# Expert gates copied over 64 rows by two loads per group in place of a TensorE spread, with the up products on four PSUM banks

## The chip, the cores and the metric

The program runs on one core of a Trainium2 chip. Its time is the device time of one execution in microseconds (us); 973.99 is the median of three runs before (973.48 to 975.29).

## The reference, cut to what matters

A batch of 128 images with 96 tokens of 64 features each goes through a tokenizer, a long convolution, a mixture of experts, an attention layer and a last layer. The change is in the mixture of experts, and in the stage before it that computes its gates.

```python
logits = tokens @ router_w.T
probs = softmax(logits)
rw, re = top_k(probs, 2)
rw = rw / rw.sum(-1)
combine = zeros((N, 8)).at[arange(N)[:, None], re].set(rw)
out = tokens
for e in range(8):
    h = gelu(tokens @ w1[e] + b1[e])
    y = h @ w2[e] + b2[e]
    out = out + combine[:, e:e + 1] * y
```

All eight experts are computed for every token, and the gate `combine[:, e]` (zero for six of the eight) multiplies the hidden values of expert e.

## The kernel before, in words

The program is a row of phases with a barrier between them: front, convolution, route, experts, attention, last layer. Each engine has its own program, written out by hand in the order in which it shall run, and the engines wait for each other on semaphores. SP issues the transfers of these phases, in order; what stands behind a waiting transfer waits too.

**Route** computes the gates in four quarters of 32 images. The DVE leaves a quarter's gates in `gates` (96 tokens by 8 x 32), PE turns them (L778), and ACT copies the turned gates, rounded to the short float32 form that a one-pass matmul takes, to `gates_high` (L691); the DVE subtracts what was lost into `gates_low` (L636). SP stores both to DRAM, 8 transfers for the high rows and 8 for the low ones per quarter (L728), so `gates_dram` has 16 rows: 8 experts twice. The stores of the third quarter stand behind the last ones of `xs`, the stores of the fourth behind those of the third, and the phase ends when all have landed (L750).

**Experts** goes over 32 groups of 4 images, 384 tokens each. Experts stand in pairs: chunk c (of 4) holds experts 2c and 2c+1, 64 features each, on 128 partitions. Every engine runs a body per step g, -2 to 35; the middle steps 6 to 29 are a loop whose trip has four bodies (`run_rings`). In body g:

- SP (L896): loads group g+2's 16 gate rows into `gate_stage` (a ring of four, L892), when group g-2 is through (`downed`); then stores the normed output of group g-4 (`xn_dram`, L901) and, after its transposed form has been copied, that one too in two halves (`xt_dram`, L906).
- PE (L977): for each chunk c the up product in two matmuls (high and low half of the weights, L920 and L922) into one of two banks `ex_up`, and the spread (L930): a matmul with the constant 0/1 matrix `sel` that copies gate row e, high plus low, over the 64 partitions of expert e, into bank `ex_gate` c. Chunks 2 and 3 wait until ACT has read the bank of chunk 0 or 1 (L918). Then, for earlier groups, the residual (L937, L939), the turn back of the sum (L962), the down product of group g-1 (L944 with the bias times gate, L950) and the turn of the normed output of group g-4 (L973).
- ACT (L1006): gelu of chunks 0 and 1 into `hidden`, the square for the norm of group g-3, gelu of chunks 2 and 3 (L1003), the copies of the sum (L1020) and of the turned output (L1025).
- DVE (L1038): sum and centre of group g-3 (L87, L92), scale of group g-4 (L118), three gate products `gated = hidden * ex_gate` (L1035), the update of `h` with group g-2 (L1055), the norm's power (L103), the fourth gate product.
- POOL (L1071): two small operations per group, variance (L109) and its power of -1/2 (L112); the DVE's power releases the first, and the second releases the DVE's scale in the next body.

```python
nc.tensor.matmul(ps_gate[c][:, 0:GT], P["sel"][:, c * 128:(c + 1) * 128], gate[r][:, :], ...)
nc.vector.tensor_tensor(cols(gated[q], c), cols(hidden, c), ps_gate[c][:, 0:GT], ALU.mult)
```

Of the kernel before, what the change touches and what calls it, by code (L numbers as in the profile page):

```python
# [161 lines left out]
def front(nc, sb, pb, sem, A, P):  # L162
# [7 lines left out]
    with ExitStack() as tmp:  # L170
# [22 lines left out]
        sel_raw = scratch("sel_raw", [2 * NE, CH * 128])  # L193
# [27 lines left out]
        for s in range(2):  # L221
# [9 lines left out]
                  (P["down_bias"][0:NE, :], A["L0_ffn_b2"]), (P["down_bias"][NE:2 * NE, :], A["L0_ffn_b2"]),  # L231
# [5 lines left out]
                  (sel_raw[:, :], A["c_sel"]), (stack_raw[:, :], A["c_stack"]), (pick_raw[:, :], A["c_pick"])]  # L237
# [5 lines left out]
        with nc.Block() as block:  # L243
# [112 lines left out]
            def _(dve):  # L356
# [35 lines left out]
                done(nc.vector.tensor_copy(P["sel"][:, :], zeros[:, :]))  # L392
                dve.wait_ge(split, count[0])
                done(nc.vector.tensor_copy(P["sel"][0:2 * NE, :], sel_raw[:, :]))
# [143 lines left out]
def route(nc, sb, pb, sem, A, P):  # L538
# [10 lines left out]
    with ExitStack() as tmp:  # L549
        def scratch(name, shape, dt=F32):  # L550
# [16 lines left out]
        gates_high, gates_low = ([scratch(f"gates_{n}{i}", [128, 2 * T], F32R) for i in range(2)]  # L567
                                 for n in ("high", "low"))
# [14 lines left out]
        gates_rested = sem("gates_rested")  # L583
# [6 lines left out]
        with nc.Block() as block:  # L590
            @block.vector
            def _(dve):
# [41 lines left out]
                def rest_gates(k):  # L634
                    dve.wait_ge(gates_copied, k + 1)
                    nc.vector.tensor_tensor(gates_low[k % 2][:, :], ps_gates[k % 2][:, 0:2 * T],  # L636
                                            gates_high[k % 2][:, :].bitcast(F32), ALU.subtract).then_inc(gates_rested, 1)

                norm_sum(nc, dve, L, group(0), 0)
                for t in range(NRG + 1):  # L640
# [8 lines left out]
                    if t >= 10 and t % PER == 2:  # L649
                        rest_gates(t // PER - 2)  # L650
# [15 lines left out]
                rest_gates(NQ - 2)  # L666
                weigh(NQ - 1)
                rest_gates(NQ - 1)

            @block.scalar  # L670
            def _(act):
# [15 lines left out]
                def copy_gates(k):  # L687
                    act.wait_ge(gates_turned, k + 1)
                    if k >= 2:
                        act.wait_ge(gates_stored[k % 2], 32 * NE * (k // 2))  # L690
                    nc.scalar.activation(gates_high[k % 2][:, :], ps_gates[k % 2][:, 0:2 * T],  # L691
                                         ACT.Copy).then_inc(gates_copied, 1)
# [23 lines left out]
            def _(sp):  # L716
# [8 lines left out]
                def store_rows(k, part, row):  # L725
                    for i in range(2):
                        for e in range(4):
                            sp.dma_start(P["gates"][row + i * 4 + e, k * QB * T:(k + 1) * QB * T].rearrange(  # L728
                                "(b t) -> b t", t=T),
# [982 lines left out]
def _constants():  # L1712
# [17 lines left out]
    for e in range(NE):  # L1730
        sel[:, e, e // 2, e % 2, :] = 1.0
# [26 lines left out]
```

## Time and profile before

| what | before |
|---|---|
| median of three runs | 973.99 us |
| the profiled execution | 971.56 us, its span 969.8 us |
| busy share of the span | PE 85%, DVE 64%, PE's weight loads 62%, ACT 45%, POOL 23% |
| experts, first to last up product (L920) | 260.8 to 412.5 us of the span |
| spread matmuls (L930) | 128, median 337 ns |
| gate products (L1035) | 128, median 554 ns |
| landing of a gate load (L892) | 1.7 us median |

The profile is one execution. A line of a timeline has the start in us from the span's start, the duration, the engine, the source line, the operation, out<-in, and in brackets how long the engine was idle before and who ended that. PEld are PE's weight loads, SPq is SP's queue: its durations are those of issuing a transfer, not of moving the bytes. Matmuls overlap, so that the step from one start to the next says what one costs, and not its duration.

### The profile page before, as it was taken

To read this page: it belongs to the slowest core of one execution; us is meant where nothing else is said; L and a number is where in the kernel's file an instruction comes from. 1 tells how busy PE (TensorE), PEld (TensorE's weight loads), DVE (VectorE), ACT (ScalarE), POOL (GpSimd) and SP (SyncE) were. 2 spreads that over 40 slices of the span, in tenths; PEclk is the share of its full clock that TensorE was granted. 3 is DMA by queue.
4 is the path that set the end of the run, shared out by engine and by line. 5 is a ranking of instruction groups with operands and counts; after the bars stand their busy time and mean duration, and the time that the engine had idled before them with its cause. 6 is when DMAs were issued, how large, how long until landed. Compare 5 with 4: busy or idle time off the path is not lost. (4 is left out here: it accounts for less than half of the span.)

```text
span 969.8 us, 19716 instructions
## 1 busy us (share of the span) xinstructions
PE 820.0 (85%) x5584; PEld 600.5 (62%) x5584; DVE 618.1 (64%) x1495; ACT 436.1 (45%) x976; POOL 219.9 (23%) x321
## 2 busy tenths in 40 slices
PE   6993164665499999949999999999996999999996
PEld 6651164655377777724454454454545889999996
DVE  1128878886278887833555555555554777777776
ACT  0003402221256666625555556556554555555553
POOL 4105815542012222210111111111111112112122
PEclk9997575555699999979999999999997999999999
DMA  9738102333001111122122122221210011111111
GB/s 170 130 83 153 25 1 53 79 76 76 17 24 44 45 45 44 45 74 74 55 69 67 54 73 62 60 71 55 69 38 17 21 29 32 25 32 24 32 24 33
DMA packets 125175, 53.31 MB, mean 55 GB/s; under 512 B 108273, under 2 KB 123653, under 8 KB 125142
## 3 DMA queue, kind: packets, MB, share of 16 engines
q1 hardware_dynamic: 117396, 50.71, 22.6%
q10 hardware_dynamic: 7234, 2.18, 1.4%
q8 instruction: 17, 0.28, 0.1%
q0 software_dynamic: 512, 0.02, 0.0%
q14 instruction: 16, 0.13, 0.0%
HBM read 31.06 MB, written 15.52 MB: 48 GB/s over the span
## 5 line engine op out<-in xcount | busy, mean ns | idle before, releaser
L109 POOL TENSOR_TENSOR ln_variance<-ln_power,norm_consts 96x4 f32<-96x4 f32 (+2 forms) x88 | 32.0, 363 | 480.6 <-DVE ln_power L103 480.6
L112 POOL TENSOR_TENSOR ln_rstd<-ln_variance,norm_consts 96x4 f32<-96x4 f32 (+2 forms) x88 | 128.7, 1462 | 6.9
L1250 ACT ACTIVATE attn<-at_scores 96x768 f32<-96x768 f32 x128 | 96.4, 802 | 37.8 <-PE at_scores L1174 37.8
L1174 PE MATMUL at_scores<-xm,x_scored 64*96 64x384 f32 x512 | 99.4, 507 | 3.4 <-issue 2.7
L1288 DVE COPY xm<-at_xm 128x384 f32<-128x384 f32 x64 | 35.7, 558 | 101.2 <-PE at_xm L1160 101.2
L98 ACT ACTIVATE ln_square<-ln_centred 96x256 f32<-96x256 f32 (+2 forms) x88 | 44.8, 509 | 115.3 <-DVE ln_centred L92 115.3
L1181 PE MATMUL at_ax<-attn,x_tokens 96*64 96x384 f32 x512 | 95.3, 493 | 0.0
L1035 DVE TENSOR_TENSOR gated<-hidden,ex_gate 128x384 f32<-128x384 f32 x128 | 69.2, 551 | 40.1 <-ACT hidden L1003 23.7
L1292 DVE COPY attn_x<-at_ax 128x384 f32<-128x384 f32 x128 | 70.8, 555 | 34.6 <-PE at_ax L1181 31.2
L1456 PE MATMUL la_y<-down_low,hidden_high 128*128 128x256 f32 (+1 forms) x384 | 83.0, 297 | 0.0
L1456 PE MATMUL la_y<-down_high,hidden_high 128*128 128x256 f32 (+1 forms) x384 | 78.1, 285 | 1.2 <-DVE chosen_output L1600 0.8
L1456 PE MATMUL la_y<-down_high,hidden_low 128*128 128x256 f32 (+1 forms) x384 | 77.8, 284 | 0.0
L1003 ACT ACTIVATE hidden<-ex_up,up_bias 128x384 f32<-128x384 f32 x128 | 69.5, 580 | 8.1 <-PE ex_up L922 5.8
L1600 DVE TENSOR_REDUCE chosen_output<-la_y 128x64 f32<-128x512 f32 x96 | 66.2, 690 | 7.0 <-DMA out<-chosen_output 2.6
L1174 PEld LDWEIGHTS at_scores<-xm,x_scored 64*96 64x96 f32 x512 | 37.9, 160 | 48.5 <-issue 43.6
L1456 PEld LDWEIGHTS la_y<-down_high,hidden_high 128*128 128x128 f32 x384 | 61.7, 190 | 2.2 <-DVE chosen_output L1600 1.1
L1160 PE MATMUL at_xm<-x_projected,score 64*128 64x384 f32 x256 | 53.9, 498 | 7.3 <-DMA x_projected<-xt_dram 6.6
L1456 PEld LDWEIGHTS la_y<-down_high,hidden_low 128*128 128x128 f32 x384 | 59.8, 190 | 0.0
L1456 PEld LDWEIGHTS la_y<-down_low,hidden_high 128*128 128x128 f32 x384 | 59.4, 192 | 0.0
L1181 PEld LDWEIGHTS at_ax<-attn,x_tokens 96*64 96x64 f32 x512 | 31.0, 136 | 44.7 <-ACT attn L1250 17.8
L1524 ACT ACTIVATE marks<-logits_now,largest_logit 128x8 fp32r<-128x8 f32 x96 | 28.9, 301 | 56.5 <-DVE largest_logit L1589 56.5
L920 PE MATMUL ex_up<-xs,up_high 128*128 (+1 forms) x128 | 49.3, 385 | 1.3
(158 smaller groups left out, 1691.5 us busy)
## 6 DMA issues: line engine op xcount, KB each, us to landing
x_projected<-xt_dram SPq DMA_DIRECT2D x64, 96.0 KB, 2.4
x_scored<-xt_dram SPq DMA_DIRECT2D x64, 96.0 KB, 2.4
image<-in_x SPq DMA_DIRECT2D x8, 441.0 KB
xs<-ln_high SPq DMA_DIRECT2D x32, 96.0 KB, 2.3
xs<-ln_low SPq DMA_DIRECT2D x32, 96.0 KB, 2.3
xn_dram<-ln_out SPq DMA_DIRECT2D x32, 96.0 KB, 1.7
xt_dram<-ln_turned SPq DMA_DIRECT2D x64, 48.0 KB, 2.0
x_tokens<-xn_dram SPq DMA_DIRECT2D x32, 96.0 KB, 2.0
```

The costliest lines, as they stand in the source:

```text
L98: nc.scalar.activation(L.square[q][:, :], L.centred[q][:, :], ACT.Square).then_inc(L.squared, 1)
L112: nc.gpsimd.tensor_tensor(L.rstd[q][:, :], L.variance[q][:, :], consts[0][:, 0:L.nb], ALU.pow).then_inc(L.rstd_ready, 1)
L920: nc.tensor.matmul(ps_up[c % 2][:, 0:GT], P["up_high"][:, c * 128:(c + 1) * 128], x, start=True, stop=False)
L1003: nc.scalar.activation(cols(hidden, c), ps_up[c % 2][:, 0:GT], ACT.Gelu, bias=P["up_bias"][:, c:c + 1]).then_inc(activated, 1)
L1035: nc.vector.tensor_tensor(cols(gated[q], c), cols(hidden, c), ps_gate[c][:, 0:GT], ALU.mult).then_inc(gated_ready, 1)
L1160: last = nc.tensor.matmul(ps_m[:, bank(s)], P["score"][side(s), k * 128:(k + 1) * 128], xp[q][side(s), :], start=True, stop=True)
L1174: last = nc.tensor.matmul(ps_s[b % 2][0:T, bank(s)], x[q][side(s), b * T:(b + 1) * T], mv, start=True, stop=True)
L1181: last = nc.tensor.matmul(ps_x[BANK_OF[b]][side(s), 0:CH * T], xt[q][:, b * D:(b + 1) * D], attn[b][:, s * CH * T:(s + 1) * CH * T], start ...
L1250: nc.scalar.activation(attn[b][:, :].rearrange("p (s n) -> p s n", s=2), ps_s[b % 2][0:T, :].rearrange("p (s n) -> p s n", s=2)[:, :, 0:CH ...
L1292: nc.vector.tensor_copy(ax[q][:, b * CH * T:(b + 1) * CH * T], ps_x[BANK_OF[b]][:, 0:CH * T]).then_inc(kept, 1)
L1456: last = nc.tensor.matmul(ps_y[t][:, 2 * a:2 * a + b - a], h[q][:, tokens], w[:, c * WIDE + a:c * WIDE + b], start=(i == 0), stop=False, s ...
L1600: nc.vector.tensor_reduce(halves(y[q][:, t * D:(t + 1) * D], 2), ps_y[t][:, :].rearrange("p (s n) -> p s n", s=2)[:, :, 0:256].rearrange(" ...
```

## The change

The gates stay float32 and are stored once, 8 rows instead of 16. In experts each group's gate rows are loaded three times: once as 8 rows for the bias product, and twice into a tile `gate_wide` (128 partitions by 4 x 384, a ring of four), where one load fills the 64 partitions of the even experts and the other those of the odd ones. Such a load has a source pattern of step 0 over the partitions, so that the same four rows are read for each of 64 partitions: 64 x 4 pieces of 1536 bytes, 393,216 bytes. The spread matmuls go, the gate products read `gate_wide`, and the four banks that held the spread gates take the up products, one each, so that the wait for ACT within a group goes. The matrix `sel`, its load and its two casts go as well.

```diff
-        gates_high, gates_low = ([scratch(f"gates_{n}{i}", [128, 2 * T], F32R) for i in range(2)]
-                                 for n in ("high", "low"))
+        turned_gates = [scratch(f"turned_gates{i}", [128, 2 * T]) for i in range(2)]
...
-                def store_gates(k):
-                    sp.wait_ge(gates_copied, k + 1)
-                    store_rows(k, gates_high, 0)
-                    sp.wait_ge(gates_rested, k + 1)
-                    store_rows(k, gates_low, NE)
+                def store_gates(k):
+                    sp.wait_ge(gates_copied, k + 1)
+                    for i in range(2):
+                        for e in range(4):
+                            sp.dma_start(P["gates"][i * 4 + e, k * QB * T:(k + 1) * QB * T].rearrange(
+                                "(b t) -> b t", t=T), turned_gates[k % 2][e * QB:(e + 1) * QB, i * T:(i + 1) * T]
                                 ).then_inc(gates_stored[k % 2], 16)
...
-        gate = [scratch(f"gate_stage{i}", [128, GT], F32R) for i in range(RING)]
+        gate = [scratch(f"gate_stage{i}", [128, GT]) for i in range(RING)]
+        wide = [scratch(f"gate_wide{i}", [128, CH * GT]) for i in range(RING)]
...
-        ps_up = [pb(f"ex_up{i}", [128, 512]) for i in range(2)]
-        ps_gate = [pb(f"ex_gate{i}", [128, 512]) for i in range(CH)]
+        ps_up = [pb(f"ex_up{i}", [128, 512]) for i in range(CH)]
...
+                by_chunk = P["gates"].rearrange("(k s) n -> s k n", s=2)
+
                 def load(g, r, edge):
                     if at_least(edge, -2, RING):
                         sp.wait_ge(downed, g - (RING - 1))
-                    sp.dma_start(gate[r][0:2 * NE, :].bitcast(F32), P["gates"][:, bass.ds(g * GT, GT)]
-                                 ).then_inc(gate_loaded[r], 16)
+                    sp.dma_start(gate[r][0:NE, :], P["gates"][:, bass.ds(g * GT, GT)]).then_inc(gate_loaded[r], 16)
+                    for s in range(2):
+                        sp.dma_start(wide[r][side(s), :].rearrange("p (k n) -> p k n", k=CH),
+                                     by_chunk[s][:, bass.ds(g * GT, GT)].unsqueeze(0).to_broadcast([D, CH, GT])
+                                     ).then_inc(wide_loaded[r], 16)
...
                 def up(g, c, edge):
-                    if at_least(edge, 0, 1) or c >= 2:
-                        pe.wait_ge(activated, g * CH + (c - 1))
+                    if at_least(edge, 0, 1):
+                        pe.wait_ge(activated, (g - 1) * CH + (c + 1))
...
-                def spread(g, r, c, edge):
-                    if c == 0:
-                        pe.wait_ge(gate_loaded[r], loads_of(g, r))
-                    if at_least(edge, 0, 1):
-                        pe.wait_ge(gated_ready, (g - 1) * CH + (c + 1))
-                    nc.tensor.matmul(ps_gate[c][:, 0:GT], P["sel"][:, c * 128:(c + 1) * 128], gate[r][:, :],
-                                     start=True, stop=True).then_inc(gate_spread, 1)
...
                     dve.wait_ge(activated, g * CH + (c + 1))
-                    dve.wait_ge(gate_spread, g * CH + (c + 1))
+                    if c == 0:
+                        dve.wait_ge(wide_loaded[r], loads_of(g, r, 2))
...
-                    nc.vector.tensor_tensor(cols(gated[q], c), cols(hidden, c), ps_gate[c][:, 0:GT],
+                    nc.vector.tensor_tensor(cols(gated[q], c), cols(hidden, c), cols(wide[r], c),
                                             ALU.mult).then_inc(gated_ready, 1)
```

On PE, one body of the experts' loop was, from its first up product to its residual:

```order
L920 MATMUL ex_up<-xs,up_high 128x384
L922 MATMUL ex_up<-xs,up_low 128x384
L930 MATMUL ex_gate<-gate_stage,sel 128x384
...
L937 MATMUL ex_down<-xs,stack_ident 128x192
L939 MATMUL ex_down<-xs,stack_ident 64x192
L962 MATMUL ex_misc<-ident,expert_sum 96x128 x2
```

and is now:

```order
L904 MATMUL ex_up<-xs,up_high 128x384
L906 MATMUL ex_up<-xs,up_low 128x384
...
L913 MATMUL ex_down<-xs,stack_ident 128x192
L915 MATMUL ex_down<-xs,stack_ident 64x192
L938 MATMUL ex_misc<-ident,expert_sum 96x128 x2
```

The two up matmuls come four times in both; the spread behind each pair is gone, so a body has 8 matmuls there instead of 12, and the rest of the body keeps its order.

On SP, one body of the same loop was (ISA and REGISTER_ALU are waits and addresses):

```order
L892 ISA
L892 DMA gate_stage<-gates_dram 16x384
L900 REGISTER_ALU
L901 ISA
L901 DMA xn_dram<-ln_out 96x256
L906 ISA
L906 DMA xt_dram<-ln_turned 64x2x96
L906 ISA
L906 DMA xt_dram<-ln_turned 64x2x96
```

and is now:

```order
L873 ISA
L873 DMA gate_stage<-gates_dram 8x384
L875 DMA gate_wide<-gates_dram 64x4x384
L875 ISA
L875 DMA gate_wide<-gates_dram 64x4x384
L884 REGISTER_ALU
L885 ISA
L885 DMA xn_dram<-ln_out 96x256
L890 ISA
L890 DMA xt_dram<-ln_turned 64x2x96
L890 ISA
L890 DMA xt_dram<-ln_turned 64x2x96
```

The two wide loads stand ahead of the three stores of the same body.

At the end of route SP had, behind its last stores of `xs`:

```order
L728 DMA gates_dram<-gates_high 32x96 x8
L728 DMA gates_dram<-gates_low 32x96 x8
```

twice over (third and fourth quarter), and has now:

```order
L714 DMA gates_dram<-turned_gates 32x96 x16
```

Of the 32 issues of these two quarters 16 are left.

## Rows read from the trace of the kernel before

**Rows 1.** Windows of 20 us: length, busy (count) PE, PEld, DVE, ACT, POOL; clock, DMA, GB/s

```profile
320.00:340.00 20.00, 19.79 (x160) 15.82 (x156) 16.10 (x38) 12.29 (x28) 4.80 (x8) 1.00 0.18 45
```

**Rows 2.** Timeline, PE, one body of experts and the start of the next

```profile
326.53 0.42 PE L920 MATMUL ex_up<-xs,up_high 128*128 x1
...
326.79 0.34 PE L922 MATMUL ex_up<-xs,up_low 128*128 x1
...
326.97 0.34 PE L930 MATMUL ex_gate<-gate_stage,sel 128*128 128x384 f32 x1
...
327.88 0.19 PEld L920 LDWEIGHTS ex_up<-xs,up_high 128*128 128x128 f32 x1 [0.37 <-ACT hidden L1003]
...
331.48 0.42 PE L920 MATMUL ex_up<-xs,up_high 128*128 x1
```

**Rows 3.** Timeline, DVE and POOL, the same stretch

```profile
329.23 0.56 DVE L1035 TENSOR_TENSOR gated<-hidden,ex_gate 128x384 f32<-128x384 f32 x1 [0.26 <-PE ex_gate L930]
...
329.77 0.42 DVE L1055 TENSOR_TENSOR h<-h,ex_misc 96x256 f32 x1
...
330.11 0.41 DVE L103 TENSOR_REDUCE ln_power<-ln_square 96x4 f32<-96x256 f32 x1
330.44 0.54 DVE L1035 TENSOR_TENSOR gated<-hidden,ex_gate 128x384 f32<-128x384 f32 x1
330.60 0.20 POOL L109 TENSOR_TENSOR ln_variance<-ln_power,norm_consts 96x4 f32<-96x4 f32 x1 [3.69 <-DVE ln_power L103]
330.87 1.00 POOL L112 TENSOR_TENSOR ln_rstd<-ln_variance,norm_consts 96x4 f32<-96x4 f32 x1
...
331.34 0.42 DVE L92 SCALAR_TENSOR_TENSOR ln_centred<-ln_total,h 96x256 f32<-96x256 f32 x1
...
332.01 0.42 DVE L118 SCALAR_TENSOR_TENSOR ln_out<-ln_centred,ln_rstd 96x256 f32<-96x256 f32 x1 [0.24 <-POOL ln_rstd L112]
```

**Rows 4.** Tile hidden, one line: a DVE product with both inputs in SBUF

```profile
L1576 DVE TENSOR_TENSOR hidden_low<-hidden,hidden_high x64: 547/552/560, 741.8 to 953.9; 128x384 fp32r<-128x384 f32 x64
```

**Rows 5.** Timeline, attention: POOL's variance beside a DVE operation with two SBUF inputs

```profile
467.48 0.41 DVE L148 TENSOR_TENSOR ln_pair<-ln_out,ln_pair 96x256 fp32r<-96x256 f32 x1
...
467.63 0.31 POOL L109 TENSOR_TENSOR ln_variance<-ln_power,norm_consts 96x4 f32<-96x4 f32 x1 [7.48 <-DVE ln_power L103]
```

**Rows 6.** Timeline, SP's queue, one body of experts

```profile
332.34 1.53 SPq L906 DMA_DIRECT2D xt_dram<-ln_turned  x2
334.15 0.35 SPq L892 DMA_DIRECT2D gate_stage<-gates_dram  x1
334.76 0.33 SPq L901 DMA_DIRECT2D xn_dram<-ln_out  x1
```

**Rows 7.** Line L721, issue of a 64x4x96 transfer: ns min/median/max

```profile
L721 SPq DMA_DIRECT2D xs<-ln_high x32: 590/617/823, 157.4 to 233.7; - x32
```

**Rows 8.** DMA, 319.8 to 339.6 (four bodies): packets, MB, share of 16 engines

```profile
q1 hardware_dynamic: 1728, 0.89, 18.0%
```

**Rows 9.** DMA, 428.5 to 432.6 (x_projected loads, 64 partitions of 1536 B)

```profile
q1 hardware_dynamic: 321, 0.40, 33.1%
```

**Rows 10.** DMA, 78.7 to 81.3 (a load of h into 64 partitions): rate in 40 slices

```profile
GB/s 0 0 16 106 158 221 228 224 224 248 201 205 173 150 177 181 189 181 209 236 276 272 291 288 291 295 272 291 276 280 284 256 278 240 215 223 207 165 152 140
```

**Rows 11.** DMA, 84 to 90 (hankel and h loads, many rows read again and again)

```profile
DMA packets 3671, 1.14 MB, mean 189 GB/s; under 512 B 3671, under 2 KB 3671, under 8 KB 3671
```

**Rows 12.** Timeline, end of route and start of experts: SP's stores and ACT's last copy

```profile
235.70 3.82 SPq L728 DMA_DIRECT2D gates_dram<-gates_high  x8
...
245.20 0.33 ACT L691 ACTIVATE gates_high<-route_gates 128x192 fp32r<-128x192 f32 x1 [3.46 <-PE route_gates L778]
...
246.76 3.67 SPq L728 DMA_DIRECT2D gates_dram<-gates_high  x8
250.47 3.67 SPq L728 DMA_DIRECT2D gates_dram<-gates_low  x8
...
255.68 1.50 POOL L1069 MEMSET gate_stage<- 128x384 f32 x4 [26.59 <-POOLq L590]
```

More of the change, by code:

```diff
@@ L865, in experts @@
         upped = sem("ex_upped")
-        gate_spread = sem("ex_gate_spread")
+        wide_loaded = [sem(f"ex_gate_wide{i}") for i in range(RING)]
         activated = sem("ex_activated")
@@ L942, in down @@
                 def down(g, r, edge):
+                    pe.wait_ge(gate_loaded[r], loads_of(g, r, 1))
                     for s in range(2):
-                        nc.tensor.matmul(ps_down[side(s), 0:GH], P["down_bias"][:, :],
-                                         of_half(gate[r][:, :].bitcast(F32), s), start=False, stop=False,
+                        nc.tensor.matmul(ps_down[side(s), 0:GH], P["down_bias"][:, :], of_half(gate[r][:, :], s), start=False, stop=False,
                                          skip_group_check=True)
@@ L981, in body @@
                             up(g, c, edge)
-                            spread(g, r, c, edge)
                     if within(edge, 1):
@@ L1002, in hidden_chunk @@
                         act.wait_ge(gated_ready, n - 3)
-                    nc.scalar.activation(cols(hidden, c), ps_up[c % 2][:, 0:GT], ACT.Gelu,
+                    nc.scalar.activation(cols(hidden, c), ps_up[c][:, 0:GT], ACT.Gelu,
                                          bias=P["up_bias"][:, c:c + 1]).then_inc(activated, 1)
@@ L1049, in body @@
                     if main:
-                        gate_chunk(g, q, 0, edge)
-                        gate_chunk(g, q, 1, edge)
-                        gate_chunk(g, q, 2, edge)
+                        gate_chunk(g, r, 0, edge)
+                        gate_chunk(g, r, 1, edge)
+                        gate_chunk(g, r, 2, edge)
                     if within(edge, 2):
@@ L1648, in program @@
     tok_dram = nc.dram_tensor("tok_dram", (B, TI, D), F32, kind="Internal").ap()
-    gates_dram = nc.dram_tensor("gates_dram", (2 * NE, B * T), F32, kind="Internal").ap()
+    gates_dram = nc.dram_tensor("gates_dram", (NE, B * T), F32, kind="Internal").ap()
     xt_dram = nc.dram_tensor("xt_dram", (D, B * T), F32, kind="Internal").ap()
@@ L1728, in _constants @@
         cols[:, r, m, :] = filt[c].T
-    sel = np.zeros((2, NE, CH, 2, D))
-    for e in range(NE):
-        sel[:, e, e // 2, e % 2, :] = 1.0
     pick = NEVER * np.stack([np.eye(NE), np.triu(np.ones((NE, NE)), 1)])
@@ L1734, in _constants @@
     return {"c_rows": rows.astype(f), "c_cols": cols.reshape(IMG, -1).astype(f), "c_ident": np.eye(128, dtype=f),
-            "c_rank": np.tile(NE - np.arange(NE, dtype=f), (T, 1)), "c_stack": np.tile(np.eye(D, 2 * D, D, dtype=f), (2, 1)), "c_sel": sel.reshape(2 * NE, CH * 128).astype(f),
+            "c_rank": np.tile(NE - np.arange(NE, dtype=f), (T, 1)), "c_stack": np.tile(np.eye(D, 2 * D, D, dtype=f), (2, 1)),
             "c_pick": pick.reshape(2 * NE, NE).astype(f)}
```

43 lines of the change are left out of this document (13 added, 30 removed).

## The prediction

> **What bounds the kernel now.** I read the windows first, to see which engine fills the experts' phase. In 20 us of its loop PE is busy 19.79, DVE 16.10, ACT 12.29 and POOL 4.80, at a granted clock of 1.00, and the DMA engines have a share of 0.18 [rows 1]. PE sets the pace there. Then PE's timeline: one body lasts from 326.53 to 331.48, 4.95 us [rows 2]. In it the matmuls of 384 columns follow each other at 0.18 us (326.79 to 326.97), and PE's weight load of chunk 2 sits 0.37 us until ACT has read the first bank. The DVE's timeline shows who is next: the DVE waits for the spread before a product (0.26) and for POOL before the scale (0.24) [rows 3], so it isn't far behind PE. SP's queue shows how much of a body goes into issuing [rows 6]. Last, the end of route: ACT copies the last gates by 245.53, SP begins their stores only at 246.76, since it is still issuing those of the quarter before, and issues until 254.14; the next phase starts at 255.68 [rows 12].
>
> **The change part by part.** All sums are made against the profiled execution (971.56 us); the median of the runs is 973.99, 2.43 more, and takes the same difference.
>
> *Route.* Per quarter 8 of 16 stores go, and the subtraction on the DVE. The third quarter's eight stores end at 239.52 (235.70 + 3.82) and nothing stands behind them [rows 12], so that SP is free when the last copy is done. It starts at about 245.6 and needs 3.67 for eight issues: 249.3 in place of 254.14, **-4.9 us**. Nothing else runs in that time that could take the place. The removed subtraction lies on the DVE ahead of the last gates and can give some 0.3 more, which I leave out.
>
> *Front.* Two casts and two small loads go. The phase ends with ACT's copies of the tokens and not with the DVE, so I cost them at nothing; without that cover they would give less than 1 us.
>
> *PE in experts.* Four spreads at 0.18 are 0.72, and the wait of 0.37 goes with the four banks: 4.95 - 1.09 = **3.86 us** for a body that never waits [rows 2]. This is no longer the bound.
>
> *DVE in experts.* The products keep their cost: a DVE product of the same shape with both inputs in SBUF has a median of 552 ns [rows 4], as one from PSUM lasts 540 to 560 [rows 3]. A body that never waits for PE or ACT is a ring of starts: three products at 0.54 (329.23 to 329.77), 1.62; update to power 0.34; power to scale 1.90 (330.11 to 332.01), which goes through POOL and not through the DVE's own work; scale to the next product 0.34, taken from update to power, which are operations of the same size [rows 3]. That is 4.20.
>
> Here the change adds a wait that nobody wrote. The fourth product now has both inputs in SBUF, and it starts at 330.44, ahead of POOL's variance at 330.60 [rows 3]. In attention the trace has that meeting: beside a DVE operation with two SBUF inputs that ran until 467.89 the variance took 0.31 until 467.94 [rows 5], and not 0.20. So POOL gets through 0.05 after the DVE's end. In experts that is 330.98 + 0.05 = 331.03 in place of 330.80, 0.23 later, and the scale with it. Bounds: 0 if a product of this kind doesn't hold POOL up, 0.23 as in rows 5; and if POOL's second operation, then starting at 331.10, meets the centre too (two SBUF inputs, 331.34 to 331.76), it would end some 0.7 later, a ring of 4.9. Before, it had started 0.47 ahead of the centre and both kept their usual durations [rows 3]; it still starts 0.24 ahead, so I take 0.23: **4.43 us**.
>
> *SP in experts.* Queue time of a body now: two stores 1.53, gap 0.28, gate load and gap 0.61, store 0.33 [rows 6], 2.75, and some 0.2 for the next wait. The two wide loads come on top. The nearest row is a transfer of the same 64 x 4 pieces, 0.617 to issue [rows 7]; with gaps of 0.03 and 0.2 that is 1.47: **4.4 us**, as much as the DVE. Bounds: 0.35 for an issue like the gate load's (3.9 in all) and 0.82 as the longest of rows 7 (4.8).
>
> *DMA in experts.* The old traffic costs 0.18 x 19.8 / 4 = 0.89 us of all 16 engines per body [rows 8]. The x_projected loads are of the new loads' kind (64 partitions, 1536 bytes each, from DRAM): 256 pieces took 0.331 x 4.1 = 1.36 us of all engines [rows 9]; the 512 of a body take 2.71, together **3.60 us**. The other bound is the rate of a busy stretch that reads the same DRAM rows again and again, 189 GB/s [rows 11]: 786,432 bytes take 4.16, together 5.05. I take the first, since size and direction are the same, and a load into 64 partitions ran at 270 to 295 GB/s for nearly a microsecond [rows 10].
>
> The Trainium skill speaks against these loads: its page SBUF — State Buffer, section "Door 1: The DMA port swizzle (why `[64,N]` ≈ `[32,N]`)", says that 64 partitions reach only half of the ports (196 GB/s measured at 1 MiB) and that two transfers to the two halves serialize. By that the two loads would take an estimated 4.0 us per body and the ring would be 4.9, not 4.45. The row with 295 GB/s into 64 partitions is above that rate, so I follow the rows, and keep the rule in the second rival.
>
> *Sum.* DVE 4.43 and SP 4.4 stand side by side; I put the body at **4.45**. From body 4 to the last up product are 27 bodies: 27 x 0.50 = **-13.5**. Bodies 1 to 3, which have no norm yet, lose PE's 1.09 each as long as the loads keep up: **-3.0** (bounds -4 and 0). The first group's wide tile is due about 6 us after the phase's start, and two loads issued behind the clearing of the ring (1.50 [rows 12]) land at about that time: **+0.5** (0 to 1.5). Together -4.9 - 13.5 - 3.0 + 0.5 = -20.9, so 950.7 for the profiled execution and 973.99 - 20.9 = **953.1** for the median.
>
> What is late next: PE, with 3.86 of 4.45, waits before its last turn for the DVE's update; the loads are issued two bodies ahead of use, and their 2.7 us fit in.
>
> **The rivals.**
> 1. *The products don't hold POOL up, and SP issues a little faster.* The ring is DVE's 4.20 or SP's 4.3: 27 x 0.65 = 17.6, total -25.0, **949.0**. For it: the fourth product's meeting with POOL is short. Against: rows 5.
> 2. *A second wait takes the gain.* Issues of the wide loads at the long end (4.8 per body), POOL's second operation caught by the centre (4.9), or loads at 200 GB/s, which is about the mean of the slices of the one load into 64 partitions [rows 10] (786,432 bytes in 3.93, body 4.82). Bodies of 4.6 to 4.9 save 9.5 to 1.4, total -17 to -8, **957 to 966**. For it: three resources end within 0.1 of each other and then meet. Against: none of the three is shown by a row of this shape. The page named above would put it at the slow end, at 4.9.
> 3. *Slower: the two wide loads bound the body.* All 64 partitions read the same four rows of DRAM at once. The loop loses what route gained when a body lasts over 4.95 + 4.9/27 = 5.13, that is, when the two loads take over 4.24 us, below 186 GB/s. At the low slices of rows 10, about 150, they take 5.24, a body 6.13: 27 x 1.18 = +31.9, and four more in the first bodies, in all +31, **1005**. For it: slices of 140 to 180 GB/s while the engines were busy [rows 10] and 189 over a whole stretch [rows 11]. Against: those were pieces of 256 and 384 bytes, and here they have 1536.
> 4. *The change hardly does anything*: bodies of 5.05 as at 189 GB/s give +2.7 against -4.9, **971 to 973**.
>
> **How the numbers follow.** The forecast (bodies of 4.35 to 4.55, 950 to 957) has 0.50, rival 1 0.13, rival 2 0.26, rival 3 0.08, rival 4 0.03. A measurement of this kernel can tell about 0.2%, 1.9 us. Faster by more: 0.50 + 0.13 + 0.26 = 0.89; within: 0.03; slower: 0.08. The range 946 to 966 holds the forecast and the first two rivals with the bounds of the small terms.
>
> **What would show it.** Right: experts' up products 4.4 to 4.5 us apart from group to group; POOL's variance in experts at 0.42 to 0.45 and not 0.20; PE idle before its turn of the output, released by the DVE's update; a DMA share near 0.8 in the loop; SP's last gate store issued by about 249.5. Wrong: variance still 0.20 (rival 1); the DVE waiting before the first product of a group for `gate_wide` (rival 2 or 3 by the length of the body); a granted clock under 1.00 in experts, which this sum doesn't hold: PE now rests 0.6 of 4.45 us per body.

## The result, and the profile after

The kernel after takes **982.2 us** (median of 6 runs, 979.5 to 985.1) where the kernel before took 973.7 beside it: a ratio of 1.0086, 95% interval 1.0061 to 1.0111, slower by 0.9%. The prediction was 953.1 and faster. The profiled execution (979.86 us, span 978.1) lies 2.4 below the median, as that of before did.

The page's slices show the place. DMA was 0.1 to 0.2 in experts and now stands at 9 in six slices (24.5 us each), at 181 to 198 GB/s:

```profile
PEclk9997575555799999978999999999997999999998
DMA  9738102333599999932222222222210111111111
GB/s 167 128 83 151 24 1 59 72 71 69 118 185 192 198 185 194 181 85 63 60 73 61 60 72 57 64 70 55 68 36 17 26 25 32 24 32 24 32 24 33
```

The same window as [rows 1] (length, busy and count of PE, PEld, DVE, ACT, POOL; clock, DMA share, GB/s): of what this view lists only the DMA engines are full (SP's queue, which it doesn't list, comes below). PE fell from 19.79 to 16.42, the DVE from 16.10 to 14.83:

```profile
320.00:340.00 20.00, 16.42 (x136) 13.47 (x136) 14.83 (x37) 11.62 (x28) 5.79 (x8) 1.00 0.99 199
```

The DVE's timeline answers [rows 3]. The wait of 0.24 for POOL before the scale (L118) has become one for the store of `ln_out`, 1.66 and 1.14 in these two bodies:

```profile
331.32 0.42 DVE L92 SCALAR_TENSOR_TENSOR ln_centred<-ln_total,h 96x256 f32<-96x256 f32 x1
333.41 0.42 DVE L118 SCALAR_TENSOR_TENSOR ln_out<-ln_centred,ln_rstd 96x256 f32<-96x256 f32 x1 [1.66 <-DMA xn_dram<-ln_out]
333.75 1.49 DVE L1012 TENSOR_TENSOR gated<-hidden,gate_wide 128x384 f32<-128x384 f32 x3
...
338.29 0.42 DVE L118 SCALAR_TENSOR_TENSOR ln_out<-ln_centred,ln_rstd 96x256 f32<-96x256 f32 x1 [1.14 <-DMA xn_dram<-ln_out]
```

The page's list of transfers (KB each, median us from issue to landing) shows why: that store is queued on SP behind wide loads that take 8.2 us, and lands after 7.6 us. With two tiles `ln_out`, the DVE waits for it two bodies later:

```profile
gate_wide<-gates_dram SPq DMA_DIRECT2D x64, 384.0 KB, 8.2
...
xn_dram<-ln_out SPq DMA_DIRECT2D x32, 96.0 KB, 7.6
```

PE's first up product of group 4 and that of group 31, 27 bodies apart: (414.61 - 273.22) / 27 = 5.24 us a body, forecast 4.45, before 4.95.

```profile
273.22 0.44 PE L904 MATMUL ex_up<-xs,up_high 128*128 128x384 f32 x1
```

```profile
414.61 0.42 PE L904 MATMUL ex_up<-xs,up_high 128*128 128x384 f32 x1
```

For all kernels below I use one simpler measure, ACT's copies of the sum (32, with first and last start), over 31 bodies. Of the kernel before, 150.5 / 31 = 4.85:

```profile
L1020 ACT ACTIVATE expert_sum<-ex_down x32: 331/331/333, 267.9 to 418.4; 128x192 f32<-128x192 f32 x32
```

Of the kernel after, 158.4 / 31 = 5.11. It begins 3.7 earlier and ends 4.2 later:

```profile
L995 ACT ACTIVATE expert_sum<-ex_down x32: 317/330/331, 264.2 to 422.6; 128x192 f32<-128x192 f32 x32
```

The spans differ by 8.3, so 4.1 lie behind the last sum: 1.5 until the first row sum of the attention phase (L87, 452.82 before and 458.55 after), 1.7 in the last layer, whose code is unchanged, and the rest in between and at the end.

### The profile page after: what moved, and what is told of

The parts are those of the page before. It is cut to its first block and busy times, and to the rows that moved or that the text cites. A ratio compares the mean times of both kernels' runs of the same rounds, so it can differ in the third digit from the quotient of the medians.

```text
span 978.1 us, 19405 instructions
## 1 busy us (share of the span) xinstructions
PE 800.5 (82%) x5456; PEld 586.5 (60%) x5456; DVE 608.7 (62%) x1489; ACT 431.9 (44%) x976; POOL 227.1 (23%) x321
## 5 line engine op out<-in xcount | busy, mean ns | idle before, releaser
L109 POOL TENSOR_TENSOR ln_variance<-ln_power,norm_consts 96x4 f32<-96x4 f32 (+2 forms) x88 | 39.2, 445 | 484.5 <-DVE ln_power L103 484.5
L1158 PE MATMUL at_ax<-attn,x_tokens 96*64 96x384 f32 x512 | 95.3, 493 | 0.0
L1012 DVE TENSOR_TENSOR gated<-hidden,gate_wide 128x384 f32<-128x384 f32 x128 | 64.9, 548 | 22.0 <-DMA gate_wide<-gates_dram 20.3
L978 ACT ACTIVATE hidden<-ex_up,up_bias 128x384 f32<-128x384 f32 x128 | 66.6, 574 | 18.7 <-PE ex_up L906 11.6
L118 DVE SCALAR_TENSOR_TENSOR ln_out<-ln_centred,ln_rstd 96x256 f32<-96x256 f32 (+1 forms) x80 | 37.8, 473 | 46.1 <-DMA xn_dram<-ln_out 37.2
```

The source lines that it names most:

```text
L109: nc.gpsimd.tensor_tensor(L.variance[q][:, :], L.power[q][:, :], consts[1][:, 0:L.nb], ALU.add).then_inc(L.variance_ready, 1)
L978: nc.scalar.activation(cols(hidden, c), ps_up[c][:, 0:GT], ACT.Gelu, bias=P["up_bias"][:, c:c + 1]).then_inc(activated, 1)
L1158: last = nc.tensor.matmul(ps_x[BANK_OF[b]][side(s), 0:CH * T], xt[q][:, b * D:(b + 1) * D], attn[b][:, s * CH * T:(s + 1) * CH * T], start ...
```

## The experiments

"Body" is that measure, the us column a median; the interval is that of the ratio to the kernel before on the same chip.

| kernel | us | interval | first, last sum | body |
|---|---|---|---|---|
| no_wide | 953.1 | 0.978-0.981 | 263.6, 395.9 | 4.27 |
| two_by_128 | 971.1 | 0.997-1.000 | 264.5, 417.8 | 4.95 |
| own_rows | 960.4 | 0.985-0.988 | 262.8, 404.4 | 4.57 |
| deep_xn | 973.4 | 1.000-1.002 | 264.7, 420.9 | 5.04 |
| ports_deep | 968.8 | 0.993-0.996 | 263.7, 415.9 | 4.91 |
| own_deep | 954.8 | 0.979-0.982 | 263.0, 402.8 | 4.51 |
| own_ports_deep | 944.0 | 0.968-0.971 | 261.6, 390.0 | 4.14 |
| same_deep | 958.4 | 0.982-0.985 | 261.0, 403.4 | 4.59 |
| far_deep2 | 975.5 | 1.000-1.005 | 264.2, 422.5 | 5.11 |
| step16_deep2 | 1013.9 | 1.039-1.044 | 263.3, 459.1 | 6.32 |
| spaced_deep2 | 968.6 | 0.993-0.997 | 264.0, 414.1 | 4.84 |
| joined_deep | 963.2 | 0.987-0.990 | 263.9, 409.1 | 4.68 |
| pad4k_deep | 967.5 | 0.993-0.996 | 262.1, 412.0 | 4.84 |
| pad1536_deep | 956.2 | 0.981-0.984 | 260.9, 402.3 | 4.56 |
| pad1536 | 961.8 | 0.987-0.990 | 261.0, 402.6 | 4.57 |
| mixed_deep | 953.9 | 0.977-0.980 | 265.6, 400.9 | 4.36 |
| one_load_deep | 1318.6 | 1.353-1.357 | 276.3, 764.3 | 15.74 |
| interleaved_deep | 945.9 | 0.971-0.974 | 263.1, 391.5 | 4.14 |

### Is it the loads?

**no_wide:**

```diff
-                    for s in range(2):
+                    for s in range(2) if edge is not None and g < RING else ():
                         sp.dma_start(wide[r][side(s), :]...
```

> The two wide loads are issued for groups 0 to 3 alone; later groups multiply by the gates of those four (the output isn't the reference's). Everything else stays: queue order, products, norm. Theory (the wide loads bound the loop): a body falls from 5.24 us to 4.3 to 4.5, 27 x 0.8 = 22 us off, about 958 to 962. Rival A (the DVE and POOL ring is longer than worked out, the products with both inputs in SBUF hold POOL up twice): bodies stay at 4.9 or more, 972 or above. Rival B (SP's issues bound the body): without two issues of 0.6 the ring is the DVE's, so this run gives 4.3 to 4.5 too and tells nothing against it; the next runs do.

Measured 953.1, body 4.27. That the time equals the forecast is chance: the forecast had a body of 4.45. Rival A falls. Rival B doesn't, since the issues went with the loads.

### Destination, source or queue?

**two_by_128:**

```diff
-                        sp.dma_start(wide[r][side(s), :]... by_chunk[s][:, ds(g * GT, GT)] ... [D, CH, GT]
+                        sp.dma_start(wide[r][:, 2*s*GT:2*(s+1)*GT]... by_chunk[s][0:2, ds(g * GT, GT)] ... [128, 2, GT]
```

> As many bytes, pieces (1536 bytes each) and issues as the kernel after, but each load goes to all 128 partitions and half the columns, where it went to 64 partitions and all columns; some gates are those of the neighbouring expert (the output isn't the reference's). Theory (64 partitions reach only part of the ways into SBUF, as the Trainium skill's page SBUF - State Buffer says): the loads' rate rises from 215 GB/s to well above 250 where they run alone, their landing falls from 8.2 us to under 5, a body comes to 4.5 or less, about 960. Rival C (64 partitions reading the same four DRAM rows set the rate): nothing changes, 980 within 3, since two rows are read 128 times. Rival D (the order in SP's queue alone): nothing changes. Rival B (SP's issues): nothing changes.

**own_rows:**

```diff
-  by_chunk[s][:, bass.ds(g * GT, GT)].unsqueeze(0).to_broadcast([D, CH, GT])
+  own[s][:, :, bass.ds(g * 16, GT)]        # own = tok_dram as (s p k n), 2 x 64 x 4 x 1024
```

> The same two loads into 64 partitions each, of the same pieces, but every partition reads four pieces of DRAM of its own (tokens of an earlier phase in place of gates; the output isn't the reference's). Theory (destination sets the rate): nothing changes, 980 within 3, about 215 GB/s where the loads run alone. Rival C (rereading the same rows): rate above 250 GB/s and bodies of 4.5 or less, about 960.

**deep_xn:**

```diff
-        xn = [scratch(f"ln3_out{i}", [T, GB * D]) for i in range(2)]
+        xn = [scratch(f"ln3_out{i}", [T, GB * D]) for i in range(RING)]
-                            dve.wait_ge(xn_stored[q], nth_of_parity(g - 6, q) * 16)
+                            dve.wait_ge(xn_stored[r], loads_of(g, r, 1) - 32)
```

> Four tiles ln3_out in place of two, so that the DVE's scale waits for the store of the group four before and not two before; the loop begins at body 10 in place of 6. Nothing is left out. Rival D (the wide loads are fast enough, but the xn store stands behind them in SP's queue): the scale's wait of 1.5 us a body goes and the body comes to 4.5, about 960. Theory (the loads bound the loop): the wait for the store goes, the DVE waits for gate_wide at the first product in its place, the body gains 0.1 to 0.3 at most, 973 to 979.

Neither destination nor source alone gave what its theory expected. The source helped most (5.11 to 4.57), the destination a little (4.95), the queue hardly (5.04; of deep_xn's gain in time most lies behind experts, see the end). deep_xn went as the theory of the loads had it: the DVE's wait for the store is gone, and a wait for the loads stands in its place. This line is from its list of waits from 300 to 380 (us in total, times, longest):

```profile
DVE gated L1013 <- DMA gate_wide<-gates_dram: 7.7, 9, 2.4
```

So the wait that the profile of after names was where the shortage came out, and not what made it.

### The four cases, with the store out of the way

The edits are those above, put together; own_ports_deep reads `own` into 128 partitions.

> two_by_128 and deep_xn together: loads to 128 partitions, and four tiles ln_out (part of the gates are the neighbour's). In two_by_128 the DMA share of the loop was 0.84 at 196 GB/s and the scale still waited for the xn store; in deep_xn the share was 0.94 at 194 GB/s and that wait was gone. Theory 2 (two separate limits: the packets of 64 partitions that read the same rows cost 0.12 us each where those of rows 9 cost 0.085, and the store stands behind the loads; either alone holds the body at 4.95 to 5.05): together they free the loop, body 4.3 to 4.6, 954 to 962. Rival C (rereading the same DRAM rows sets the rate, the destination matters little): share above 0.9 and body 4.8 to 5.0, 968 to 973.

> own_rows and deep_xn together: 64 partitions, each piece from a place of its own in DRAM (tokens in place of gates), four tiles ln_out. Theory (into 64 partitions the engines can't go above about 215 GB/s, 985 KB a body): share stays at 0.94 or more, body 4.5 to 4.6 as in own_rows, 957 to 961. Rival D (in own_rows only the store behind the loads was left): body 4.3 to 4.4, 953 to 956.

> 128 partitions, each piece from a place of its own, four tiles ln_out (tokens in place of gates). With own_deep, ports_deep and deep_xn it makes the four cases of destination and source with the store out of the way. Theory (destination and source both cost): the packets are the cheapest of the four, 0.08 us or less, share below 0.75, body 4.3, 952 to 956. If the destination doesn't matter: share and time as own_deep.

Bodies: gates 5.04 into 64 partitions and 4.91 into 128; own pieces 4.51 and 4.14. Theory 2 fell, since ports_deep stayed at 4.91. With own pieces the destination makes 0.37. From 300 to 380, own_deep has the engines at 95.3%:

```profile
DMA packets 16448, 17.12 MB, mean 214 GB/s; under 512 B 5869, under 2 KB 16446, under 8 KB 16446
...
q1 hardware_dynamic: 16446, 17.09, 95.3%
```

own_ports_deep moves more bytes at 77.4%, and the DVE waits for nothing but POOL:

```profile
DMA packets 18223, 18.91 MB, mean 236 GB/s; under 512 B 6535, under 2 KB 18222, under 8 KB 18222
...
q1 hardware_dynamic: 18222, 18.89, 77.4%
```

How dear the destination is can be read best at the start of experts, from 256 to 260, where several loads are queued. Into 64 partitions own_deep ran at 216 GB/s there, and own_ports_deep into 128 at 340, both with full engines (packets overlap a little, hence shares over 100%):

```profile
DMA packets 605, 0.86 MB, mean 216 GB/s; under 512 B 43, under 2 KB 605, under 8 KB 605
...
q1 hardware_dynamic: 605, 0.86, 109.5%
```

```profile
DMA packets 948, 1.36 MB, mean 340 GB/s; under 512 B 63, under 2 KB 948, under 8 KB 948
...
q1 hardware_dynamic: 948, 1.36, 101.2%
```

The 0.37 of the loop doesn't show that price alone. The issues are as many, but not as long: SP needs 1.40 us for own_deep's two wide loads and 0.98 for own_ports_deep's. In own_deep SP's queue is about as full as the engines, as it is in pad1536 below, where the lines stand. No run takes issues from SP and leaves the bytes, so which of the two holds such a loop at 4.5 to 4.6 isn't shown.

### What is it about the source?

"Own pieces" changed four things: the sharing of addresses, their distance, the step from group to group, and the tensor that is read.

**same_deep:**

```diff
-  own[s][:, :, bass.ds(g * 16, GT)]
+  own[s][0, :, bass.ds(g * 16, GT)].unsqueeze(0).to_broadcast([D, CH, GT])
```

> own_deep with one thing changed: all 64 partitions of a load read the four pieces of one partition, as the gates are read in the kernel after, but from the place in DRAM that own_deep read from (tokens in place of gates). Theory 3 (that the pieces of one load are the same addresses is what makes the packets dear): body 5.0 as in deep_xn, 970 to 975. Rival E (where the gates lie, or that the four rows stand 98,304 bytes apart, is what is dear): body 4.5 as in own_deep, 953 to 957.

Measured 4.59: **that 64 partitions read the same addresses costs next to nothing** (0.08 against own_deep), and my Theory 3 fell. Left were the layout, the step and the tensor's place.

**far_deep2** reads `tok_dram` as `(k s n)` with the gates' distances, **step16_deep2** the gates at `g * 16`, **spaced_deep2** stores the gates as `(s g k x)` with x = 1024 floats, of which 384 are used.

> same_deep with the pieces laid out as the gates are: the four pieces of a load 98,304 bytes apart, the two loads 49,152 apart, 1536 bytes on from group to group; still in the tokens' place in DRAM (the output isn't the reference's). Rival E1 (the layout of the rows is what is dear): body 5.0 as in deep_xn, 970 to 975. Rival E2 (the gates' own place in DRAM, or what else uses it): body 4.6 as in same_deep, 956 to 960.

> deep_xn with one thing changed: from group to group the wide loads move on by 64 bytes and not 1536, as in own_deep and same_deep, so that successive groups read nearly the same bytes; rows of the gates as they lie (later groups get the first groups' gates). If it is the rows' distance of 98,304 bytes or the gates' place: body 5.0, 970 to 975. If new DRAM addresses in each group are what is dear: body 4.6, 956 to 960.

> The whole computation: deep_xn with the gates stored so that the four pieces of a load lie 4096 bytes apart, as in same_deep (groups 16,384 bytes apart, the two loads 524,288). If the rows' distance is what is dear: body 4.5 to 4.7, 955 to 963, faster than the kernel before. If new addresses in each group, or the gates' place: body 5.0, 970 to 975.

far_deep2 has same_deep's tensor and the gates' layout, and a body of 5.11 (deep_xn 5.04). So it isn't the place. step16_deep2 went the other way than either theory had it, 6.32: where the step of 64 bytes kept the reads of all groups at one spot of each far row, it was worse, while same_deep with that step and pieces 4096 bytes apart was fast. spaced_deep2, with its pieces 4096 bytes apart, came out at 4.84, neither fast nor slow. Its packets are cheap: the engines are at 79.6% from 300 to 380, where deep_xn has 93.8% for the same bytes, within 1%. But with the gates stored this way the small load of the eight gate rows takes SP 0.75 us to issue and not 0.29, the profile shows no wait of SP's in this stretch, and in the loop a gate load comes every 4.9 to 5.4 us (the 4.84 holds the shorter first bodies too). So I take SP's queue to set the pace there, though no run shortens its issues, and the 4.84 for no evidence against the distance. One body of it, to the next gate load:

```profile
330.08 0.75 SPq L876 DMA_DIRECT2D gate_stage<-gates_dram  x1
330.92 1.50 SPq L878 DMA_DIRECT2D gate_wide<-gates_dram  x2
332.69 0.38 SPq L888 DMA_DIRECT2D xn_dram<-ln_out  x1
333.25 1.51 SPq L893 DMA_DIRECT2D xt_dram<-ln_turned  x2
335.04 0.75 SPq L876 DMA_DIRECT2D gate_stage<-gates_dram  x1
```

All this points to the distance of 98,304 bytes. The last edit is one number, the length of a row, and moves nothing but the places of the gates in DRAM:

```diff
-    gates_dram = nc.dram_tensor("gates_dram", (NE, B * T), F32, kind="Internal").ap()
+    gates_dram = nc.dram_tensor("gates_dram", (NE, B * T + 384), F32, kind="Internal").ap()
```

(+ 1024 in pad4k_deep.)

> The whole computation: deep_xn with one number changed, each row of gates in DRAM is 4096 bytes longer, so that the four pieces of a load lie 106,496 bytes apart in place of 98,304. If the round distance is what is dear: body towards 4.6 as in same_deep, 957 to 963. If it is that few addresses far apart are read by all partitions, whatever the distance: body 5.0, 970 to 975. The Trainium skill, page DMA: Bandwidth & Descriptors, section Latency and other measured facts, has a row on the pitch of rows in HBM by which 4 KiB more bring the full rate back where the pitch is a large power of two; here the pitch is three times one.

> The same with rows 1536 bytes longer, the pieces of a load 101,376 bytes apart. If the round distance is what is dear and any odd distance mends it: as pad4k_deep. If only the place of a piece within some kilobytes counts: between the two. If the distance doesn't matter: 970 to 975.

> The kernel after with one number changed: rows of gates in DRAM are 1536 bytes longer; two tiles ln_out as it has. If the distance of the rows is the main cost of the change: most of the loss goes, body 4.5 to 4.7, 958 to 966, faster than the kernel before. If the store behind the loads were the main cost: body 4.9 or more, 972 or above.

**384 unused floats per row bring deep_xn from 5.04 to 4.56, and the kernel after itself from 982.2 to 961.8.** pad1536 from 300 to 380:

```profile
DMA packets 16569, 17.28 MB, mean 216 GB/s; under 512 B 5869, under 2 KB 16569, under 8 KB 16569
...
q1 hardware_dynamic: 16569, 17.28, 98.3%
```

The kernel after moved 195 GB/s there. SP's queue is full as well in pad1536. From 300 to 380 the profile shows no wait of SP's, its gaps are 0.38 at most, but for 0.66 to 0.71 at each turn of the loop, and the steps from gate load to gate load repeat from trip to trip, 4.60 on average:

```profile
330.34 0.29 SPq L873 DMA_DIRECT2D gate_stage<-gates_dram  x1
330.73 1.49 SPq L875 DMA_DIRECT2D gate_wide<-gates_dram  x2
332.42 0.45 SPq L885 DMA_DIRECT2D xn_dram<-ln_out  x1
333.05 1.49 SPq L890 DMA_DIRECT2D xt_dram<-ln_turned  x2
334.74 0.33 SPq L873 DMA_DIRECT2D gate_stage<-gates_dram  x1
```

Since pad1536 issues the same transfers as the kernel after, SP's issues are not what made the 5.11. Of the 11% between them one half is shorter packets (0.936 x 1280 / 15113 = 79 ns of an engine for the mean packet, now 76), the other fewer idle engines (93.6 and 98.3%). This is the kernel after:

```profile
DMA packets 15115, 15.60 MB, mean 195 GB/s; under 512 B 5489, under 2 KB 15113, under 8 KB 15113
...
q1 hardware_dynamic: 15113, 15.57, 93.6%
```

The start of experts shows the distance best. From 256 to 260, with loads queued, the kernel after has the engines at 67.5% and moves 138 GB/s; padded it is 210, with the engines full:

```profile
DMA packets 389, 0.55 MB, mean 138 GB/s; under 512 B 31, under 2 KB 389, under 8 KB 389
...
q1 hardware_dynamic: 389, 0.55, 67.5%
```

```profile
DMA packets 588, 0.84 MB, mean 210 GB/s; under 512 B 40, under 2 KB 588, under 8 KB 588
...
q1 hardware_dynamic: 588, 0.84, 109.7%
```

It comes and goes: from 262 to 270 the kernel after reaches 215 GB/s with the same rows.

The Trainium skill has such an effect in its page DMA: Bandwidth & Descriptors, section "Latency and other measured facts": where the rows of a tile, one per partition, lie large powers of two apart in HBM, the copy slows down; +4 KiB restored the full rate there and +192 bytes did not. These runs agree that distance matters and padding helps, here with four rows three times 32 KiB apart that all partitions read; they differ in the dose, since 4 KiB more per row gave 4.84 and 1.5 KiB more 4.56. Once padded, the deeper ring of `ln_out` is worth nothing in the loop (4.57 without, 4.56 with).

### Versions that go further

**joined_deep** stores the gates as two rows `(s g k n)`, so that a partition's four pieces are one of 6144 bytes; two loads of 64 partitions.

> The whole computation: gates in DRAM by group, so that a partition's four pieces lie side by side and come as one piece of 6144 bytes; two loads of 64 partitions, four tiles ln_out. Only 128 packets a body in place of 512, the same bytes and the same addresses for 64 partitions. Theory 3: the rate stays at about 195 GB/s, body 4.9 to 5.1, 968 to 975. If a packet's fixed share is what is dear (1536 bytes in 0.12 us): the rate rises towards the 214 of own_deep or above, body 4.5 or less, 955 or less.

4.68: neither expectation; better than the old layout, not better than the padding. As in spaced_deep2 the small load takes SP 0.75, a gate load comes every 4.7 to 5.2 us, and the engines are at 83.6%: by the same reading SP's queue is the bound, and the run tells little of the price of a packet.

**one_load_deep** has that layout and one load of `[2, D, CH * GT]`.

> The whole computation: gates lie in DRAM as two rows of all even and all odd experts, group by group, so that one load per group brings 6144 bytes to each of 128 partitions, with four tiles ln_out; SP issues one wide load a body and not two. Theory 2: the body comes to the ring of DVE and POOL, 4.3 to 4.5, as with the loads left out (4.27 there), 953 to 960, faster than the kernel before. Rival C (all partitions reading the same DRAM rows set the rate): body 4.8 to 5.0, 968 to 973.

1318.6, which nobody expected. DMA of one load from 310 to 320:

```profile
DMA packets 92, 0.52 MB, mean 52 GB/s; under 512 B 4, under 2 KB 8, under 8 KB 92
...
q1 hardware_dynamic: 92, 0.52, 12.7%
```

12.7% is about 2 of 16 engines, and the load's outermost count is 2. The Trainium skill says so in its page DMA: Bandwidth & Descriptors, section "Rules for kernel authors" (an outermost count below 16 confines a transfer to that many engines), and here it is seen; the run tells nothing of rival C.

**mixed_deep**, made from the kernel before: chunks 0 and 1 by wide loads, chunks 2 and 3 by PE's spread; four up banks, two gate banks; 12 stored rows.

> The whole computation: the gates of experts 0 to 3 come by two wide loads of half the size, those of experts 4 to 7 by two matmuls from high and low rows as in the kernel before; four up banks and two gate banks, twelve rows stored per quarter, four tiles ln_out. DMA per body 393 KB + 200 KB at 195 GB/s is 3.0 us and no longer the bound; PE 4.95 - 0.36 - 0.37 = 4.2 us; the DVE ring 4.2. Theory 3: body 4.2 to 4.4, route 2 us shorter, 950 to 958, faster than the kernel before. If the bytes weren't the limit but the wait behind them, or if PE and DVE hold each other up: body 4.6 or more, 962 or above.

953.9, as theory 3 had it; since it halves the bytes, it tells nothing of their price.

**interleaved_deep** lets the two experts of a chunk alternate over the partitions, so that the load's outermost count is 64:

```diff
+  sp.dma_start(wide[r][:, :], P["gates"][:, ds(g * CH * GT, CH * GT)].unsqueeze(0).to_broadcast([D, 2, CH * GT]))
-  both(P["up_high"][:, :], P["up_low"][:, :], up[:, :])
+  turned = lambda t, order: t[:, :].rearrange(f"p ({order}) -> p k f s", k=CH, s=2)
+  both(turned(P["up_high"], "k f s"), turned(P["up_low"], "k f s"), turned(up, "k s f"))
```

> The whole computation: joined_deep with the hidden rows of a chunk's two experts alternating over the 128 partitions (weights and biases reordered in the front), so that one load per group, cut into 64 parts, brings 6144 bytes to each of the 128 partitions; four tiles ln_out. In joined_deep, with two loads into 64 partitions, the body was 4.68. Theory (destination, layout and the store behind the loads are three costs that add): with all three mended the body is 4.15 to 4.4, as with pieces of their own into 128 partitions (4.14), 944 to 954, at least level with mixed_deep (953.9). If the two rows that all partitions read still set the rate: body 4.6 or more, 960 or above.

**945.9 us, 2.6 to 2.9% faster than the kernel before**, body 4.14 as with own pieces into 128 partitions, though each row is read by 64 of them, and with one wide issue of 0.64 on SP in place of two. DMA from 300 to 380:

```profile
DMA packets 10128, 18.67 MB, mean 233 GB/s; under 512 B 5832, under 2 KB 7704, under 8 KB 10126
...
q1 hardware_dynamic: 10126, 18.65, 71.5%
```

## Why the prediction was wrong, point by point

- **The failed step is the DMA term**: "the 512 of a body take 2.71, together 3.60 us", and so loads that "fit in". From 262 to 270 the wide loads run all but alone:

```profile
DMA packets 1196, 1.72 MB, mean 215 GB/s; under 512 B 85, under 2 KB 1195, under 8 KB 1195
...
q1 hardware_dynamic: 1195, 1.71, 107.9%
```

  A packet took 1.079 x 8 x 16 / 1195 = 0.116 us of an engine, where rows 9 gave 0.331 x 4.1 x 16 / 256 = 0.085. 512 of them take 3.70, with the old traffic's 0.89 that is 4.59. Rows 9 had the same piece, direction and 64 partitions, but in a stretch with the engines at a third, and another layout of addresses. A price per packet taken there didn't hold where the engines are full. In the loop of the kernel after they were busy 0.936 x 5.11 = 4.78 us of a body, so that the wide loads took 4.78 - 0.89 = 3.89 and not 2.71; in pad1536 they were busy 0.983 x 4.57 = 4.49, which leaves 3.60 for the wide loads alone. If the old traffic kept its 0.89, full engines into 64 partitions made 0.89 of the error, and the distance of the rows 0.29 more, with engines idle for 6.4% and not 1.7%. The loads did not fit in, and the DVE waited for the store behind them.
- **The rule that was set aside.** I followed a peak of 295 GB/s in [rows 10] against the page SBUF — State Buffer of the Trainium skill, section "Door 1: The DMA port swizzle (why `[64,N]` ≈ `[32,N]`)". Less than a microsecond at 256 to 295, in a row whose mean is 208, is no rate for a loop. The start of experts bears the rule out, 216 GB/s into 64 partitions against 340 into 128. The page's 196 GB/s is below the 210 to 221 measured there (pad1536 and same_deep); its table gives about 218 as the limit of large transfers. Its body of 4.9 came nearer than mine in part by luck: at 210 to 221 the two loads take 3.56 to 3.74 and the body, with the old traffic's 0.89, 4.45 to 4.63, and the distance of the rows, which the rule doesn't have, is the rest.
- **Rival 3** had the right mechanism with its reason wrong: not "read the same four rows at once" (same_deep, interleaved_deep), but how far apart those rows lie, and the 64 partitions. Its point of decision, 5.13, held: 5.24, and slower.
- **DVE ring 4.20 + 0.23**: the 0.23 was right (POOL's variance 0.44 to 0.45, power to scale 2.12 in own_ports_deep, forecast 2.13), the products were oversized: starts 0.47 apart and not 0.54, so 4.19 between two loop turns. This is how it stood there:

```profile
342.66 1.49 DVE L1013 TENSOR_TENSOR gated<-hidden,gate_wide 128x384 f32<-128x384 f32 x3
344.06 0.41 DVE L1033 TENSOR_TENSOR h<-h,ex_misc 96x256 f32 x1
344.39 0.41 DVE L103 TENSOR_REDUCE ln_power<-ln_square 96x4 f32<-96x256 f32 x1
...
346.51 0.42 DVE L118 SCALAR_TENSOR_TENSOR ln_out<-ln_centred,ln_rstd 96x256 f32<-96x256 f32 x1 [0.46 <-POOL ln_rstd L112]
346.85 1.52 DVE L1013 TENSOR_TENSOR gated<-hidden,gate_wide 128x384 f32<-128x384 f32 x3
```

- **SP 4.4**: near. In pad1536 the two wide issues and the gap behind them take 1.69 (forecast 1.47) and SP's body 4.60, of which 0.1 is the loop's turn, which the sum left out. In the kernel after the dearer loads hid it.
- **Route -4.9**: right. SP's sixteen stores end at 249.12 (249.3 forecast):

```profile
235.97 13.15 SPq L714 DMA_DIRECT2D gates_dram<-turned_gates  x16
```

- **First bodies -3.0 + 0.5**: wrong by 3.5. The first tile landed late, 11.0 us after the phase's start at 250.67 where the first product had come after 6.3. The loads of four groups were issued one behind the other and shared the engines, and from 256 to 260 they ran at 138 GB/s where pad1536 had 210; there the first product came 8.6 after the phase's start. This is the kernel after:

```profile
261.64 1.97 DVE L1012 TENSOR_TENSOR gated<-hidden,gate_wide 128x384 f32<-128x384 f32 x4 [17.11 <-DMA gate_wide<-gates_dram]
```

- **The clock**, named as outside the sum, stood at 0.96 of full speed from 300 to 380 and at 1.00 in pad1536. It was at the lower level (0.50) from 306.5 to 309.5 and from 368 to 371, after PE had waited 1.35 and 2.10 for the DVE; after a wait of 1.92 at 320 it stayed at 1.00. In the stretch at 1.00, from 320 to 340, PE had 3.6 of 20 us to spare and a body still took 5.0 (five scales, L118, from 318.24 to 338.29), so I take the clock for a follower; no run holds it fixed.
- **The sum.** Of the 29 us between forecast and result, 27 x 0.79 = 21 are the loop, 3.5 the start, and 4.1 lie behind experts, which the sum took as unchanged.

**Open** stay four things. Why rows 98,304 bytes apart are slow: the runs show that the distance matters, not by what mechanism, nor why 1.5 KiB of padding beats 4 KiB (4.56 and 4.84, with the same transfers on SP). Why step16_deep2 is so slow. What lies behind experts: the last layer, with unchanged code, took 217.8 us before, 219.5 after and 216.5 in deep_xn, and pad1536 and pad1536_deep, with equal loops, differ by 5.6 us. Of the 8.8 us that deep_xn gains on the kernel after, the loop holds 2.2. And whether SP's queue or the DMA engines hold the padded loop at 4.6.

## What to carry to other kernels

Moving a spread from TensorE to DMA turns a small matmul into bytes. Price them by a stretch with full engines and the same destination, never by a row in which the engines are idle most of the time, and add up the issuing queue as well: it can be full without any wait showing. When loads are slow, change one thing about the addresses first: 384 unused floats per row gave back 20 us. A wait for a store may be the loads ahead of it in the queue.

## What the runs showed of the hardware

- A load's rows 98,304 bytes apart: 195 GB/s in the loop and 138 from 256 to 260; 98,304 + 2 x 1536 = 101,376 apart: 216 and 210 GB/s, with only the rows' length changed.
- Into 64 partitions queued loads ran at 210 to 221 GB/s with the engines full, into 128 at 340. The loops took 211 to 216 (64 partitions: own_rows, own_deep, same_deep, pad1536; SP's queue about full too) and 233 to 236 (128, with a quarter of the engines to spare).
- SP took 1.40 to 1.50 us to issue two loads of 64 x 4 pieces, 0.98 for two of 128 x 2, and 0.75 in place of 0.29 for the small load of eight gate rows once it was addressed as 4 x 2 rows.
- 64 partitions that read the same addresses were no slower than that by more than 0.08 us a body.
- At the turn of the four-body loop SP's next issue comes 0.66 to 0.71 us after the last in pad1536, where it comes after 0.19 to 0.26 in the other bodies. In own_ports_deep ACT's sums stand 4.63, 3.92, 4.19 and 4.17 apart, trip after trip, so that most of the delay at the turn is made up in the next body; the kernel before, bound by PE, shows 4.94 to 4.96 throughout.
